# fp32 attention scores on four row groups, with the maximum as a ninth row, in a chain of mLSTM, attention and expert layers

## The diff under test

q, k and the maximum stay fp32. Head h lies on partitions 32 * (h % 4) to 32 * (h % 4) + 7 and slot h // 4 of the free dimension, and the maximum of the scores is the ninth row of the queries against a row of -1 in the keys. Each product contracts over 8 rows (maxima) or 9 rows (scores) of one of four row groups. The maxima are made for head h ^ 2 beside the scores of head h, and the products of the two kinds alternate. The splits into pieces and the passage through DRAM are gone; operands are copied from SBUF to SBUF. In B, ScalarE copies q, k and their rotated partners with the bias out of PSUM, and GpSimd multiplies by cosine and sine and adds; in C, ScalarE writes q and k. Projections lead by three items in place of four. In A the exponentials run one head ahead with four buffers in place of two, and the normalised transpose has one buffer in place of two.

```diff
-PIECES = 3
-STACK = PIECES * PIECES * AD
-M_ROWS = PIECES
+ROWS = 32
+SLOTS = P // ROWS
...
-            o = d * AH + h
+            o = (h % SLOTS) * ROWS + d * (AH // SLOTS) + h // SLOTS
+            depth[o] = d
...
-    "rope": dict(values=((1, 0), (3, 0)), group=3, operand=(3, 9), v=6, mrow=4, turn=(6, 10), oT=13, out=2, xT=14, xn=12, stats=(0, 2, 3)),
-    "plain": dict(values=((1, 0), (3, 0)), group=3, operand=(3, 9), v=6, mrow=4, turn=(6, 10), oT=13, out=2, xT=14, xn=5, stats=(0, 2, 3)),
-    "cross": dict(values=((1, 1), (2, 0), (2, 1), (3, 1)), group=3, operand=(4,), v=NONE, mrow=5, turn=(8, 12), oT=14, out=NONE, xT=12, xn=10, stats=(3, 5, 6)),
+    "rope": dict(values=((1, 0), (3, 0)), group=3, operand=(3, 9), v=6, mrow=3, turn=(6, 10), oT=13, out=1, xT=14, xn=12, stats=(0, 2, 3)),
+    "plain": dict(values=((1, 0), (3, 0)), group=3, operand=(3, 9), v=6, mrow=3, turn=(6, 10), oT=13, out=1, xT=14, xn=5, stats=(0, 2, 3)),
+    "cross": dict(values=((1, 1), (2, 0), (2, 1), (3, 1)), group=3, operand=(4,), v=NONE, mrow=3, turn=(8, 12), oT=14, out=NONE, xT=12, xn=10, stats=(3, 5, 6)),
...
+                b, w, x = (s, u, h + 1) if h < MH - 1 else (s + 1, v1, 0)
+                if live(b):
+                    k = b * MH + x
+                    if x == 0:
+                        eng.wait_ge(acol_done, b + 1)
                     eng.wait_ge(decay_done, k + 1)
-                    after(eng, p_done, k - 1)
-                    nc.scalar.activation(e.m_d[:, h % 2, 0:T], e.m_f[:, u, h, :], ACT.Exp, bias=e.m_acol[:, u, 0, h:h + 1])
-                    nc.scalar.activation(e.m_d[:, h % 2, T:CAUSAL], e.m_fd[:, u, h, :], ACT.Exp, bias=e.m_acol[:, u, 1, h:h + 1]).then_inc(exp_done, 1)
+                    after(eng, p_done, k - 3)
+                    nc.scalar.activation(e.m_d[:, x % 4, 0:T], e.m_f[:, w, x, :], ACT.Exp, bias=e.m_acol[:, w, 0, x:x + 1])
+                    nc.scalar.activation(e.m_d[:, x % 4, T:CAUSAL], e.m_fd[:, w, x, :], ACT.Exp, bias=e.m_acol[:, w, 1, x:x + 1]).then_inc(exp_done, 1)
...
-    N_STEP = 2 * (PIECES - 1)
-    N_READ = PIECES + (0 if cross else PIECES * PIECES)
-    MR = PIECES * AH * J
+    N_READ = NQK * SLOTS
+    MR = AH * J
     qs, ks = e.a_qs, (e.a_ks_cross if cross else e.a_ks)
+    place = lambda h: (slice((h % SLOTS) * ROWS, (h % SLOTS) * ROWS + AD), h // SLOTS)
+    place_m = lambda h: (slice((h % SLOTS) * ROWS, (h % SLOTS) * ROWS + AD + 1), h // SLOTS)
+    max_col = lambda h: ((h % SLOTS) * (AH // SLOTS) + h // SLOTS) * J
...
-    LEAD = {"v": 3, "xT": 5, "qk0": 4, "qk1": 4}
+    LEAD = {"v": 3, "xT": 4, "qk0": 3, "qk1": 3}
...
-    VALUES_AT = {x: t for t, x in enumerate(at["values"])}
+    VALUES_AT = {x: (t,) for t, x in enumerate(at["values"])}
+    ONE_BURST = {at["values"][-2]: tuple(range(KT))}
+    bursts = lambda s: ONE_BURST if isinstance(s, int) and s < base + 2 else VALUES_AT
     LOOPED = (base + 24, base + 24) if cross else (base + 4, base + 24)
-    PIPE = (base - 5, base + NB + 1, *LOOPED, 4)
-
-    def split(pool, src, parts, left, done, count, last):
-
-        for c in range(PIECES):
-            now = src if c == 0 else left(c - 1)
-            if c:
-                pool.wait_ge(done, count + 2 * c)
-            alone(pool, e)
-            nc.gpsimd.tensor_copy(parts(c), now).then_inc(done if c + 1 < PIECES else last, 1)
-            if c + 1 < PIECES:
-                pool.wait_ge(done, count + 2 * c + 1)
-                nc.gpsimd.tensor_tensor(left(c), now, parts(c), ALU.subtract).then_inc(done, 1)
...
-        def scores_max(b, u4, h, m):
+        def scores_max(b, u4, h, m, t):
             k = b * NUN + h * UH + m
-            after(eng, max_done, k + 1 - BACK[h * UH + m])
-            if h == 0 and m == 0:
+            rows, g = place(h ^ 2)
+            if t == 0:
+                after(eng, max_done, k + 1 - BACK[h * UH + m])
+            if t == 0 and h == 0 and m == 0:
                 eng.wait_ge(stacked, (b + 1) * (16 * N_READ))
                 if cross:
-                    eng.wait_ge(kv_stacked, 16 * PIECES * PIECES)
+                    eng.wait_ge(kv_stacked, 16 * SLOTS)
             dst = bank[SQ[TURN[h * UH + m]]]
             if cross:
-                x = nc.tensor.matmul(dst[:, :], qs[0:STACK, u4, h, m * P:(m + 1) * P], ks[0:STACK, h, :], start=True, stop=True)
+                nc.tensor.matmul(dst[:, :], qs[rows, u4, g, m * P:(m + 1) * P], ks[rows, g, :], start=True, stop=True).then_inc(sq_ps, 1)
             else:
-                for t in range(J):
-                    x = nc.tensor.matmul(dst[:, t * T:(t + 1) * T], qs[0:STACK, u4, h, t * P:(t + 1) * P], ks[0:STACK, u4, h, :], start=True, stop=True)
-            x.then_inc(sq_ps, 1)
-
-        def scores(b, u4, h, m):
+                x = nc.tensor.matmul(dst[:, t * T:(t + 1) * T], qs[rows, u4, g, t * P:(t + 1) * P], ks[rows, u4, g, :], start=True, stop=True)
+                if t == J - 1:
+                    x.then_inc(sq_ps, 1)
+
+        def scores(b, u4, h, m, t):
             k = b * NUN + h * UH + m
-            after(eng, exp_done, k - 1)
-            if h == 0 and m == 0:
-                eng.wait_ge(mstack, (b + 1) * 16)
+            rows, g = place_m(h)
+            if t == 0:
+                after(eng, exp_done, k - 1)
+            if t == 0 and h == 0 and m == 0:
+                eng.wait_ge(mstack, (b + 1) * (16 * SLOTS))
                 if cross:
                     eng.wait_ge(kv_k, 1)
-                    eng.wait_ge(kv_v, 1)
-            for t in range(2):
-                c = (2 * m + t) * P
-                kk = ks[0:STACK + M_ROWS, h, c:c + P] if cross else ks[0:STACK + M_ROWS, u4, h, c:c + P]
-                x = nc.tensor.matmul(bank[ST + (h * UH + m) % 2][:, t * T:(t + 1) * T], kk, qs[0:STACK + M_ROWS, u4, h, :], start=True, stop=True)
-            x.then_inc(st_ps, 1)
+                    eng.wait_ge(kv_v, 2)
+            c = (2 * m + t) * P
+            kk = ks[rows, g, c:c + P] if cross else ks[rows, u4, g, c:c + P]
+            x = nc.tensor.matmul(bank[ST + (h * UH + m) % 2][:, t * T:(t + 1) * T], kk, qs[rows, u4, g, :], start=True, stop=True)
+            if t == 1:
+                x.then_inc(st_ps, 1)
...
-                    if live(s + 2):
-                        scores_max(s + 2, (par + 2) % 4, h, m)
-                    if live(s):
-                        scores(s, par, h, m)
-                    t = VALUES_AT.get((h % GH, m))
-                    if t is not None and h < GH and live(s - 1):
-                        values(s - 1, (par + 3) % 4, NGR - 1, t)
-                    if t is not None and h >= GH and live(s):
-                        values(s, par, h // GH - 1, t)
+                    for t in range(2):
+                        if live(s + 2) and (t == 0 or not cross):
+                            scores_max(s + 2, (par + 2) % 4, h, m, t)
+                        if live(s):
+                            scores(s, par, h, m, t)
+                    for t in bursts(s).get((h % GH, m), ()):
+                        if h < GH and live(s - 1):
+                            values(s - 1, (par + 3) % 4, NGR - 1, t)
+                        if h >= GH and live(s):
+                            values(s, par, h // GH - 1, t)
...
-                    eng.wait_ge(msplit, s + 2)
+                    eng.wait_ge(max_done, (s + 2) * NUN)
                     after(eng, out_done, s - 1)
-                    nc.tensor.transpose(e.bank_b16[T_BANK][0:MR, 0:P], e.a_mpart[:, v1, :, :].rearrange("p c g -> p (c g)"), e.identb).then_inc(mrow_ps, 1)
+                    nc.tensor.transpose(bank[T_BANK][0:MR, 0:P], e.a_max[:, v1, :], e.ident).then_inc(mrow_ps, 1)
...
-                    after(eng, mwrote, (s + 1) * 16)
-                    nc.scalar.activation(e.a_mrow[0:MR, :], e.bank_b16[T_BANK][0:MR, 0:P], ACT.Copy).then_inc(mrow_done, 1)
-                if cross and h == at["operand"][0] + 1 and live(s + 4):
-                    b = s + 4
-                    eng.wait_ge(qk_ps, b + 1)
-                    after(eng, split_done, b - 1)
-                    nc.scalar.activation(e.a_qk[:, u, 0, :], bank[Q_BANK][:, 0:T], ACT.Relu, bias=e.bias_col[:, C_CQS:C_CQS + 1], scale=A_SCALE).then_inc(qk_read, 1)
+                    after(eng, mstack, (s + 1) * (16 * SLOTS))
+                    nc.scalar.activation(e.a_mrow[0:MR, :], bank[T_BANK][0:MR, 0:P], ACT.Copy).then_inc(mrow_done, 1)
+                if rope and h - 1 in at["operand"] and live(s + 3):
+                    b, i = s + 3, at["operand"].index(h - 1)
+                    k = b * NQK + i
+                    eng.wait_ge(qk_ps, k + 1)
+                    after(eng, turned, k)
+                    nc.scalar.activation(e.a_pre[:, 0, :], bank[Q_BANK][:, 0:T], ACT.Identity, bias=e.bias_col[:, cq + i:cq + i + 1])
+                    nc.scalar.activation(e.a_pre[:, 1, :], bank[Q_BANK][:, T:2 * T], ACT.Identity, bias=e.bias_col[:, C_BQR + i:C_BQR + i + 1]).then_inc(qk_read, 1)
```

(180 more changed lines are left out.)

35 lines of the change are left out of this document (11 added, 24 removed).

## The program it belongs to

```python
# x: [32, 256, 128] fp32; eight residual layers, a layer norm before each
x = x + mlstm(ln(x))            # A
x = x + experts(ln(x))          # M
x = x + attention_rope(ln(x))   # B
x = x + experts(ln(x))          # M
x = x + attention(ln(x))        # C
x = x + receptance(ln(x))       # R
x = x + cross_attention(ln(x))  # D, 512 shared keys and values
x = x + receptance(ln(x))       # R

# B, C and D: 16 heads of depth 8
q, k, v = heads(x @ wq.T + bq), heads(x @ wk.T + bk), heads(x @ wv.T + bv)
# B only: q and k are turned by position,
#   even' = even * cos - odd * sin, odd' = even * sin + odd * cos
# D only: keys and values come from two inputs shared by the batch;
#   q, k and v go through relu, and the queries are added to the output
out = softmax(q @ k.T / sqrt(8)) @ v
# B and C: out @ wo.T + bo
```

## The kernel as it stood

| quantity | value |
|---|---|
| time before, median of 3 runs | 4083.28 us (4081.12 to 4104.0) |
| profiled execution, own time | 4076.96 us |
| profiled execution, span | 4075.2 us |
| mean granted TensorE clock | 0.931 |
| TensorE matmul busy | 3821.9 us (94%) |
| VectorE busy | 2970.7 us (73%) |
| ScalarE busy | 2196.9 us (54%) |
| GpSimd busy | 1543.2 us (38%) |
| DMA moved | 251.06 MB, mean 62 GB/s |
| exponential of a unit, 128x512, ScalarE | 597 ns each, x2048 |
| maxima of a unit in B and C, VectorE | 681 ns each, x1024 |
| maxima of a unit in D, VectorE | 687 ns each, x1024 |
| stage A; B; C; D | about 0 to 770; 1200 to 1840; 2240 to 2870; 2960 to 3980 us of the span |

### One profiled run, no edit

How to read it: one execution, slowest core, us unless ns; L and a number is a source line. 1 busy time by engine, 2 the same in 40 slices (tenths; PEclk the granted TensorE clock), 3 DMA queues, 4 the chain that set the end, 5 groups by cost and what they waited for, 6 DMA issues and landing times.

```text
span 4075.2 us, 94372 instructions
## 1 busy us (share of the span) xinstructions
PE 3821.9 (94%) x28272; PEld 2557.1 (63%) x28272; DVE 2970.7 (73%) x7803; ACT 2196.9 (54%) x4713; POOL 1543.2 (38%) x2997
## 2 busy tenths in 40 slices
PE   6999999799988999989999799999969999999998
PEld 4777777699975565548989455555823444444438
DVE  3777777688867888857888677886554688888855
ACT  4666666333323666663333266666614577777775
POOL 2434434364444555524444344442521111211106
PEclk9999999799987999999999699999955699999999
DMA  4111111122214444422222344443020011111101
GB/s 127 53 52 41 52 50 43 44 83 83 83 65 92 91 92 93 94 41 84 83 83 83 76 94 92 94 94 65 1 52 18 25 28 32 34 34 28 34 9 42
DMA packets 129907, 251.06 MB, mean 62 GB/s; under 512 B 25332, under 2 KB 105116, under 8 KB 105500
## 3 DMA queue, kind: packets, MB, share of 16 engines
q1 hardware_dynamic: 125380, 245.77, 23.2%
q10 hardware_dynamic: 4288, 2.24, 0.2%
HBM read 208.75 MB, written 39.19 MB: 61 GB/s over the span
## 4 chain that ended last, share of the span: by engine, by line
PE 60%; DMA 11%; DVE 4%; issue 2%; POOL 1%; SPq 1%; ACT 1%; DVEq 0%; POOLq 0%; ACTq 0%
PE bank L641 12%; PE bank L1106 11%; PE bank L1091 9%; DMA bounce_m<-arena 7%; PE bank L1074 7%; PE bank L652 6%; PE bank L1077 3%; PE bank L1151 2%; DMA arena<-bounce_m 2%; PE bank L1170 1%; DVE arena L1271 1%; DMA bounce<-arena 1%; PE bank L228 1%; SPq L1389 1%; PE bank L1139 1%
## 5 line engine op out<-in xcount | busy, mean ns | idle before, releaser
L1201 ACT ACTIVATE arena<-bank 128x512 f32<-128x512 f32 x2048 | 1160.2, 597 | 674.9 <-PE bank L1091 648.8
L1091 PE MATMUL bank<-arena 75*128 75x256 bf16 x4096 | 823.1, 284 | 38.6 <-DMA arena<-bounce_m 33.5
L1273 DVE TENSOR_REDUCE arena<-bank 128x2 f32<-128x512 f32 x1024 | 682.5, 681 | 238.3 <-PE bank L1077 222.6
L1271 DVE TENSOR_REDUCE arena<-bank 128x1 f32<-128x512 f32 x1024 | 670.0, 687 | 227.0 <-PE bank L1074 218.7
L1106 PE MATMUL bank<-arena 128*32 128x256 f32 x8192 | 687.1, 409 | 3.3 <-ACT arena L1209 2.8
L641 PE MATMUL bank<-arena,w 128*128 128x256 f32 x2304 | 567.4, 386 | 5.8 <-POOL arena L812 4.0
L1091 PEld LDWEIGHTS bank<-arena 75*128 75x128 bf16 x4096 | 400.0, 101 | 267.4 <-issue 57.8
L193 POOL TENSOR_TENSOR ln_rstd<-ln_var,neg_half 128x2 f32<-128x2 f32 x256 | 179.5, 701 | 879.2 <-DVE ln_var L188 878.3
L695 ACT ACTIVATE arena<-bank 128x512 f32<-128x512 f32 (+1 forms) x320 | 178.0, 556 | 561.2 <-PE bank L641 531.4
L1074 PE MATMUL bank<-arena 72*128 72x512 bf16 x1024 | 434.3, 427 | 24.1 <-DMA arena<-bounce 21.1
L641 PEld LDWEIGHTS bank<-arena,w 128*128 128x128 f32 x2304 | 416.5, 192 | 61.8 <-issue 8.4
(11 more groups left out here) (159 smaller groups left out, 5841.2 us busy)
## 6 DMA issues: line engine op xcount, KB each, us to landing
arena<-bounce_s SPq DMA_DIRECT2D x64, 1024.0 KB, 4.6
arena<-bounce SPq DMA_DIRECT2D x288, 192.0 KB
arena<-bounce SPq DMA_DIRECT2D x576, 64.0 KB
arena<-bounce_f SPq DMA_DIRECT2D x32, 1024.0 KB, 4.6
bounce<-arena SPq DMA_DIRECT2D x160, 192.0 KB, 2.1
x_res<-L_attn_a_x SPq DMA_DIRECT2D x4, 1024.0 KB, 9.6
out<-x_res SPq DMA_DIRECT2D x32, 128.0 KB, 1.7
bounce_m<-arena SPq DMA_DIRECT2D x96, 24.0 KB, 7.2
```

The costliest lines, as they stand in the source:

```text
L1091: x = nc.tensor.matmul(bank[ST + (h * UH + m) % 2][:, t * T:(t + 1) * T], kk, qs[0:STACK + M_ROWS, u4, h, :], start=True, stop=True)
L1201: nc.scalar.activation(weights[:, w0:w0 + 2, :].rearrange("p t q -> p (t q)"), bank[ST + (h * UH + m) % 2][:, :], ACT.Exp).then_inc(exp_do ...
L1271: o = nc.vector.tensor_reduce(e.a_max[:, u, h * J + m:h * J + m + 1], src[:, :], X, ALU.max)
L1273: o = nc.vector.tensor_reduce(e.a_max[:, u, h * J:(h + 1) * J], src[:, :].rearrange("p (t k) -> p t k", k=T), X, ALU.max)
```

## Forecast, written ahead of the run

The prediction took TensorE to bound the three attention stages. From 4083 us it added 410 (cross) and 150 (rope and plain) and took off 40 (work removed): 4603, given as 4600 us, range 4330 to 4800.

## Timing with the edit

New time over old: 1.7152, so slower.

The changed kernel takes 7022.44 us against 4093.64 us for the kernel before on the same chips: ratio 1.7152, 95% interval 1.708 to 1.7225. It is slower by about 2929 us. The profiled execution has a span of 7016.9 us at a mean granted TensorE clock of 0.63.

A forecast was written before the change was run, and what follows sets the result against it.

The forecast's parts named there:

- plus 520 us: Whole kernel: plus 410 us in the cross stage, plus 150 in rope and plain, minus 40 for what goes away.
- priced the middle: Rope and plain: a pair takes 0.9 us if groups run freely, 1.3 if products start in order; half taken, 0.1 a unit.
- 0.15 us a unit: Rope and plain: 0.1 us for pairs plus 0.05 us for changing between tiled and whole-array products, times 1024: plus 150 us.
- 0.40 us more a unit: Cross stage: both units of a head share two row groups, 0.85 us to about 1.25; times 1024 units, plus 410 us.
- What was to go away: GpSimd splits, DRAM bounces, one lead iteration and some stage A waits: mostly off TensorE's path, so minus 40 us.

## Review

### Why the prediction was wrong

**The direction was right, the size was far off: the granted clock was left out.** The prediction priced every product at the speed that the stages had before and summed plus 520 us; plus 2929 us were measured. The step that failed is the one in which it carried durations at full clock over to a kernel whose score products read 8 or 9 rows of the array. In the changed kernel the granted clock is 0.50 to 0.56 through the rope, plain and cross stages, that is mostly the lower of the two levels, 1.2 GHz in place of 2.4. Before, it was 1.00 in the rope stage (1400 to 1700 us), 0.93 to 1.00 in the plain one (2400 to 2800 us), and 1.00 in most of the cross stage (from 3232 us on). TensorE was not idle there: it was busy for 99% to 100% of the time. What changed was what kept it busy.

**The main cause is the few rows, and that is shown from both sides.** With the products of the changed kernel reading all 32 rows of their group, the 23 or 24 further rows holding zeros on the side of the queries, the clock came back to 0.97 to 1.00 and the kernel took 5109.45 us: 1913 of the 2929 us. With the kernel before cut to 8 and 11 rows of its 72 and 75, its clock fell to 0.50 in the cross stage, and it took 5453.11 us beside 4073.43 us, with no fp32 score product and no score products side by side in it. So it is neither the data type nor the row groups. The number of rows is not the whole account of the clock: with 32 rows but one row group at a time it stood at 0.50 over the last 150 us of the cross stage, and the kernel before, with 72 and 75 rows, stood at 0.50 from 2983 to 3232 us before it went to 1.00 with the same products, TensorE fully busy from 3050 us on. What decides there stays open. The page "TensorE: Matmul & The Clock Gate" of the Trainium skill (section "What's actually happening") says that the clock is set by how busy TensorE has been. By that rule alone a stage that is 100% busy would stand at full clock; here one stood at 0.50 for 2250 us, so a busy share in a profile does not tell the clock, and the measurement decides.

**Four row groups do run side by side, but a pair still costs more than before.** The prediction left open whether a pair of neighbouring rope units would take 0.9 us, as before, or 1.3 us, and priced the middle. At the restored clock such a pair, eight products on four groups, took 1.27 us (1604.90 to 1606.17 us of the run with 32 rows), and 1.09 us in a later run (1505.25 to 1506.34 us, with other work moved out from between pairs). One after another, at the 0.48 us that an fp32 product of 256 columns takes in the mLSTM stage, the eight would need 3.84 us. That is an estimated factor of 3.0 to 3.5. The Trainium skill, page "TensorE: Matmul & The Clock Gate", section "Measured speedup vs the span model", gives 3.07 for four row tiles with 512 columns; this case is near it. It was not enough: the four bf16 products of a unit had taken 0.45 us together, 0.90 us for a pair.

**The rope and plain stages at full clock were under-sized.** The prediction took 0.15 us a unit; the run with 32 rows shows 1.57 against 1.09 us and 1.47 against 1.05 us, 0.45 us a unit or about 460 us in 1024 units. Two terms of it can be read from its timeline: a pair takes 1.27 us where it took 0.90, and a unit that stands alone between products of the whole array takes 1.07 us (1603.26 to 1604.33) where it took 0.45, because only two of the four groups have work. With three of the eight pairs of an item parted, these two sizes make an estimated 0.35 us of the 0.45 us a unit. Moving the other work out from between pairs took 51 us off the plain stage (752.3 to 701.6 us). The rope stage grew by 28 us (804.4 to 832.7 us): in 600 us of it the wait for the operand transfers rose from 21 to 61 us, and one of 24 us for ScalarE came up. The kernel as a whole moved by 13 us, which single executions do not tell from nothing.

**The cross stage at full clock was sized about right.** The forecast was 0.40 us more a unit, because both halves of a head queue on the same two row groups; measured was 1.36 against 0.85 us, 0.51 us more. Turning the order so that neighbouring units use other groups brought 1.18 us and took 230 us off the kernel, 202 of them in the cross stage. That shows the cause for 0.18 us of the 0.51 us. Of the other 0.33 us an estimated 0.15 us lies in the two of eight units that stand alone between bursts of values (1.06 us where a unit took 0.45 us); the rest is open.

**What was to go away did go, and was worth little.** The splits and the passage through DRAM are gone (GpSimd busy 1543 to 1086 us, 251 to 144 MB moved), but TensorE had waited for those transfers for only about 80 us in all (33.5, 25.9 and 21.1 us); in the changed kernel it waits about 13 us for the new ones (2.8 and 10.0 us), with 32 rows about 42 us (4.8 and 37.6 us). The forecast of 40 us is of that size; no run measured it alone.

**The tally.** 7022 - 5109 = 1913 us came back with the clock. Of the other 1036 us (5109.45 - 4073.43), read from the first to the last score product of each stage, 527.5 us lie in the cross stage (934.1 to 1461.6 us), 242.2 us in the rope stage (552.3 to 794.5 us) and 216.5 us in the plain stage (542.2 to 758.7 us). Some 42 us more lie between the rope and the cross stage. A part of all this is clock again: by mean clock and span (0.933 of 5107.7 us, 0.931 of 4075.2 us), the kernel with 32 rows stood at the lower level for about 684 us and the kernel before for about 562 us, 122 us more, worth at most 61 us by this estimate.

### What to carry to other kernels

Before replacing dense products on TensorE by narrow ones on row groups, ask what the clock will be: the same work with 8 or 9 rows ran at half clock, and filling up to 32 rows with zeros on one side cost no product time and gave back 27% of the kernel's time. It did so only while two or four groups were at work; with one group at a time the clock stood at 0.50 even so. Row groups did not pay here at full clock either: a pair of units on four groups took 1.09 to 1.27 us where the stacked bf16 form took 0.90 us, and a unit alone between whole-array products, on two of four groups, took 1.07 us in place of 0.45 us. Price a change first at both clock levels, and read the clock line of the profile before any busy share.

### What the runs showed of the hardware that was not expected

- A fully busy TensorE can stand at half clock for a whole stage: 100% busy, clock 0.50, from 4500 to 6750 us in the changed kernel. The stages of whole-array fp32 products behind the plain and the cross stage were back at 1.00 within about 30 us of the last score product (4181.5 to 4210 us, 6915.4 to 6940 us).
- It can do so with 72 and 75 rows too, for a time: from 3050 to 3200 us of the kernel before TensorE was 100% busy at 0.50, and from 3232 us on it stood at 1.00 with products of the same kinds. What lifted it was not tried.
- Products over 32 rows on one row group at a time stood at 0.50 with TensorE 100% busy (4880 to 4980 us of the run with 32 rows); with two groups at a time, just before, the clock was 1.00.
- Rows that hold zeros on one side of the product still count for the clock: 0.50 to 0.56 with 8 or 9 rows, 0.97 to 1.00 with 32, same data otherwise.
- Four products on four row groups started within 0.03 us of each other (1605.69 to 1605.72 us of the changed kernel), though other products of the first two groups stood between them in program order.
- The expert layer between the rope and plain stages was less dense in the run with 32 rows, with TensorE busy for 379.9 of 400 us (2080 to 2480 us) against 378.2 of 380 us (1850 to 2230 us) in the kernel before, though its work is the same. What caused it was not tried.
